# First recurrent layer: the order of softmax rows, masks, statistics, feed-forward and the first block of memory scores within a round

## The edit

The first memory block of round n+1 is computed in round n, ahead of `project_out`, and masked in round n, between the two halves of `share_q`; the first block of the first round comes ahead of the loop. VectorE takes `norm_stats` of the next round ahead of the softmax maxima, all of `turn_probs` ahead of the second mask and the feed-forward statistics, and `times_z` of the second half ahead of `take_v`. ScalarE loads one table that holds both exp and tanh where it loaded one for tanh and then, behind the tanh, one for exp and ln.

```diff
@@ TensorE
+            memory_scores(0, 0, 0)
             with pe.Fori(0, NSEQ // 2) as m:
...
                     pe.wait_ge(sz_taken, TILES * n + TILES)
-                    memory_scores(n, par, 0)
+                    pe.sem_inc(pe_step, 1)
                     own_scores()
                     memory_scores(n, par, 1)
...
                     denominators(n + 1, 1)
+                    memory_scores(n + 1, 1 - par, 0)
                     for a in range(TILES):
                         project_out(n, a)
@@ ScalarE
-                    load_gelu_tanh(nc)
+                    load_exp_tanh(nc)
                     for a in range(TILES):
                         act.wait_ge(sz_in_psum, TILES * n + a + 1)
                         v.activation(th[:, a, :], bank[:, ROW + a, 0:D], ACT.Tanh, scale=0.5).then_inc(th_ready, 1)
-                    load_exp_ln(nc)
@@ VectorE
+            mask_memory(0, 0)
             with dve.Fori(0, NSEQ // 2) as m:
...
+                    norm_stats(nc, c, s, n + 1)
                     for odd in range(2):
                         dve.wait_ge(scores_in_psum, 2 * n + odd + 1)
                         v.tensor_reduce(top[:, odd, :], dots(odd), AX, ALU.max)
...
-                    norm_stats(nc, c, s, n + 1)
-                    mask_memory(0)
                     norm_apply(nc, c, s, n + 1, False)
...
-                    mask_memory(1)
                     v.drain()
                     turn_probs(0)
+                    turn_probs(1).then_inc(probs_ready, 1)
+                    mask_memory(n, 1)
                     for a in range(TILES):
                         dve.wait_ge(gelu_done, TILES * n + a + 1)
                         v.bn_stats(hstats[:, a, :], h[:, a, :])
...
-                    turn_probs(1).then_inc(probs_ready, 1)
                     elu_plus_1(n + 1, 1 - par, 0)
+                    mask_memory(n, 2)
                     elu_plus_1(n + 1, 1 - par, 1)
-                    mask_memory(2)
                     times_z(n + 1, 1 - par, 0)
-                    mask_memory(3)
+                    mask_memory(n, 3)
                     elu_plus_1(n + 1, 1 - par, 2)
                     elu_plus_1(n + 1, 1 - par, 3)
+                    times_z(n + 1, 1 - par, 1)
                     for a in range(TILES):
                         take_v(n + 1, 1 - par, a)
-                    times_z(n + 1, 1 - par, 1)
                     share_q(n + 1, 1 - par, 0)
+                    mask_memory(n + 1, 0)
                     share_q(n + 1, 1 - par, 1)
```

More of the change, by code:

```diff
@@ L124, with load_exp_tanh @@
 GELU_TANH_SET = 10
+EXP_TANH_SET = 0
+def load_exp_tanh(nc):
+    nc.scalar.add_instruction(mybir.InstLoadActFuncSet(name=nc.get_next_instruction_name(),
+                                                       engine=mybir.EngineType.Activation,
+                                                       act_func_set_id=EXP_TANH_SET, ins=[], outs=[]))
 def load_gelu_tanh(nc):
@@ L469, in layer0 @@
         th_ready = sem("th_ready")
+        pe_step = sem("pe_step")
         sz_taken = sem("sz_taken")
@@ L606, in _ @@
                     turn_x(n + 1)
[L607 to L610, removed]
+                    for j in range(NCH0):
+                        project_qk(n + 1, 1 - par, j)
                     heads_out(n, par, 0)
@@ L771, in _, with mask_memory @@
                 take_v(0, 0, a)
+            def mask_memory(n, j):
+                dve.wait_ge(mem_scores, NCH0 * n + j + 1)
+                dve.wait_ge(out_done, NCH0 * n + j + NCH0 - 1)
+                v.tensor_tensor(memT[:, j % 2, :, :], bank[:, MEM:MEM + 2, 0:WIDE],
+                                c.mem_mask[:, :].unsqueeze(1).to_broadcast([P, 2, WIDE]), ALU.mult)\
+                    .then_inc(mem_masked, 1)
+            mask_memory(0, 0)
             with dve.Fori(0, NSEQ // 2) as m:
@@ L774, in _ @@
                     n = 2 * m + par
[L776 to L781, removed]
                     def turn_probs(odd):
```

## The program it belongs to

```python
def step(carry, inp):
    mem, z = carry
    sq = elu(q_s) + 1.0
    att_mem = sq @ mem / (sq @ z)
    sk = elu(k_s) + 1.0
    mem = mem + einsum('bhlk,bhlv->bhkv', sk, v_s)
    z = z + sk.sum(axis=-2, keepdims=True).transpose(0, 1, 3, 2)
    att_dot = softmax(einsum('bhik,bhjk->bhij', q_s, k_s) * scale, axis=-1)
    att = gate * att_mem + (1.0 - gate) * (att_dot @ v_s)
    return ((mem, z), att)
...
h = gelu(einsum('btd,hd->bth', x, absmean(W_fc)))
h = layernorm(h, ln_w, ln_b)
return einsum('bth,dh->btd', h, absmean(W_proj))
```

## Baseline

| what | value |
|---|---|
| median of 3 runs | 3066.57 us (3063.77 to 3068.05) |
| profiled execution, time and span | 3067.96 us, span 3065.1 us |
| busy share of the span | PE 82%, DVE 76%, ACT 56%, POOL 11% |
| busy tenths, slices 2 to 8 of 40, PE / DVE / ACT | 7 / 7 / 6 |
| granted clock, mean over the execution | 0.845 |
| first gelu (L685) of two rounds that follow each other | 429.79 and 463.82 us |

### One profiled run, no edit

How to read it: one execution, slowest core, us unless ns; L and a number is a source line. 1 busy time by engine, 2 the same in 40 slices (tenths; PEclk the granted TensorE clock), 3 DMA queues, 4 the chain that set the end, 5 groups by cost and what they waited for, 6 DMA issues and landing times. The chain is left out here.

```text
span 3065.1 us, 55428 instructions
## 1 busy us (share of the span) xinstructions
PE 2518.5 (82%) x18804; PEld 1909.3 (62%) x18804; DVE 2332.1 (76%) x6047; ACT 1725.6 (56%) x3461; POOL 323.5 (11%) x356
## 2 busy tenths in 40 slices
PE   1777777779999999977746888888888889888886
PEld 1555555557777777765544666666666666656665
DVE  2777777768888888867426888888888888888887
ACT  1666666656565556644334555656656556656554
POOL 0000000000000000003230111111111111111111
PEclk9989988989999999989875877777777777777777
DMA  7000000000000000020112334433333434433334
GB/s 212 1 0 0 0 0 0 0 1 1 1 0 1 0 1 0 1 74 14 40 54 63 94 90 104 104 86 81 84 90 91 104 91 104 99 82 84 83 88 113
DMA packets 86514, 163.66 MB, mean 53 GB/s; under 512 B 18856, under 2 KB 45616, under 8 KB 86320
## 3 DMA queue, kind: packets, MB, share of 16 engines
q0 software_dynamic: 20480, 62.93, 10.8%
q1 hardware_dynamic: 64640, 98.15, 9.9%
q10 hardware_dynamic: 1200, 0.27, 0.1%
HBM read 92.60 MB, written 9.99 MB: 33 GB/s over the span
## 5 line engine op out<-in xcount | busy, mean ns | idle before, releaser
L1124 ACT ACTIVATE b_neg<-b_neg,b_nmax 128x128 f32<-128x128 f32 (+1 forms) x512 | 190.9, 444 | 213.1 <-DVE b_nmax L1278 213.1
L2527 ACT ACTIVATE d_probs<-l_bank,w_b 128x256 f32<-128x256 f32 x512 | 210.7, 469 | 155.7 <-PE l_bank L2365 153.3
L2790 DVE TENSOR_TENSOR_SCAN d_state<-w,d_state 128x1024 f32<-128x1024 f32 x128 | 291.0, 2284 | 3.7 <-issue 3.3
L2365 PE MATMUL l_bank<-xnT,w_w 128*128 128x256 f32 x1024 | 245.1, 382 | 13.7 <-ACT d_probs L2527 13.7
L2376 PE MATMUL l_bank<-w_w,d_probs 128*128 128x128 f32 x2048 | 252.7, 276 | 0.0
L2376 PEld LDWEIGHTS l_bank<-w_w,d_probs 128*128 128x128 f32 x2048 | 244.9, 192 | 11.7 <-ACT d_probs L2527 5.3
L2295 PE MATMUL l_bank<-w 9*128 9x256 f32 x1040 | 208.7, 669 | 26.4 <-ACT w L2450 18.9
L94 POOL TENSOR_TENSOR ln_rstd<-ln_var_eps,minus_half 128x2 f32<-128x2 f32 x50 | 64.0, 1279 | 1503.3 <-DVE ln_var_eps L88 1503.3
L2489 ACT ACTIVATE w<-d_delta,d_negA 128x255 f32<-128x255 f32 x520 | 220.2, 499 | 0.0
L2365 PEld LDWEIGHTS l_bank<-xnT,w_w 128*128 128x128 f32 x1024 | 184.7, 190 | 40.4 <-ACT d_probs L2527 20.6
L2295 PEld LDWEIGHTS l_bank<-w 9*128 9x128 f32 x1040 | 123.5, 319 | 97.1 <-issue 31.5
(11 more groups left out here) (405 smaller groups left out, 5759.0 us busy)
## 6 DMA issues: line engine op xcount, KB each, us to landing
d_bct<-l_bc SPq DMA_DIRECT2D x132, 512.0 KB, 3.9
d_state<-d_state POOLq DMA_DIRECT2D x96, 512.0 KB, 6.5
d_state<-d_state POOLq DMA_DIRECT2D x32, 256.0 KB, 4.1
x_sorted<-x SPq DMA_DIRECT2D x1, 2560.0 KB, 16.6
w<-in_L_ffn_w_dram SPq DMA_DIRECT2D x1, 2048.0 KB, 9.5
w_w<-in_L_ffn_W_dram SPq DMA_DIRECT2D x1, 2048.0 KB
c2e_xg<-x_sorted SPq DMA_DIRECT2D x16, 128.0 KB
y_sorted<-c2e_yo SPq DMA_DIRECT2D x16, 128.0 KB, 1.8
```

The costliest lines, as they stand in the source:

```text
L1124: done = nc.scalar.activation(neg[:, slot, cols], neg[:, slot, cols], ACT.Exp, bias=nmax[:, slot, a:a + 1], scale=-1.0)
L2365: done = nc.tensor.matmul(bank[:, b, i * T:(i + 1) * T], w.w1[:, e, k * P:(k + 1) * P], x1T[:, :], start=True, stop=True)
L2527: done = v.activation(hid[:, e % 2, k, :], bank[:, b, i * T:(i + 1) * T], ACT.Gelu, bias=w.b1[:, e, k:k + 1])
L2790: done = v.tensor_tensor_scan(group, dA[i][:, g % (NG - 1), :, :].rearrange("p m t -> p (m t)"), group, 0.0, ALU.mult, ALU.add)
```

## Timing with the edit

Run time went down by 1.5%.

The changed kernel takes 3017.92 us (median of 4 runs, 3017.04 to 3020.41) against 3065.89 us before: a ratio of 0.9846 with a 95% interval of 0.9834 to 0.9859, or 48 us less. The prediction had the direction and a little over half of the size.

A forecast was written before the change was run, and what follows sets the result against it. No engine was taken as full: a chain crossing engines bounds the first layer's rounds, its largest hole at the turn. Net 1.7 us a round over 16 rounds, 27 us, gave 3040 us, range 3022 to 3059.

The forecast's parts named there:

- The wait that the forecast named: At the turn of each first-layer round, TensorE stands 3.3 us before the second memory block until VectorE masks the first.
- about 1.5 us reaches the division of the queries: Through the masks, about 1.5 us of the feed-forward rows' 3.0 us earlier start was to last to the queries' division.
- the order on VectorE: Eight transposes of 0.435 us and a 0.956 us mask before feed-forward statistics: normalisation no earlier or a microsecond later, ScalarE waiting.
- The start of the feed-forward products: At the turn, the feed-forward rows were to start near 458.7 us, 3.0 us earlier.
- The maxima: On VectorE at the turn, about 0.9 us later, behind statistics costing about as much as the idle 1.06 us there.
- The end of the round: The 0.92 us block moves before the closing products; earlier denominators and tanh table pay for it and leave 0.2 us.
- The dropped table load: The table load that the change drops was said to lie in idle time; no gain was given for it.

## Looking back

### Why the prediction had the direction and missed the size

The forecast was 3040 us, 3022 to 3059; 3018 was measured, below the range. The wait that the forecast named was there, and the change takes it away. What that brings was put too low.

**The main cause of the measured 48 us is that TensorE no longer stands 3.3 us for the first mask at the turn of each round: the feed-forward products start 2.86 us after the closing of the round before (its last products on VectorE) instead of 7.14, and 3.7 to 4.0 us of this lead reach the division of the queries.** At the end of the round 0.7 us is paid back, since the first memory block now stands there, and a round is 3.3 us shorter.

**The half clock behind the wait** was a second cost of the kernel before, and it overlaps with the first. There TensorE had the full clock when it began to wait, and then ran eight memory products in 1.65 us and four feed-forward records in 3.24 us, at a granted clock of 0.50 and 0.61. With three products that nothing reads put into that wait, the wait itself left as long as it was, these took 0.92 and 1.98 us, and the kernel was 29.5 us faster. In the changed kernel the clock is worth much less. In its last four rounds the feed-forward products, though not the memory block ahead of them, ran at half clock again and took 3.4 to 3.7 us, and these rounds were no more than 0.2 us longer than the others. So the 29.5 us are no share of the 48.

**The step that failed** is the term "about 1.5 us reaches the division of the queries". The following table counts in us from the end of the closing: 454.57 before, 419.56 after, and 481.52 for a round after with the half clock in the feed-forward products.

| step | before | after | after, half clock | predicted, and measured |
|---|---|---|---|---|
| softmax maxima start | 1.75 | 1.56 | 1.56 | 0.9 later; 0.2 earlier |
| feed-forward products start | 7.14 | 2.86 | 2.86 | 3.0 earlier; 4.3 earlier |
| feed-forward products end | 10.38 | 4.84 | 6.48 | length not in the sum; 1.3 shorter at full clock |
| normalisation of the feed-forward rows starts | 16.05 | 13.48 | 13.48 | same to 1 later; 2.6 earlier |
| division of the queries, first half | 28.24 | 24.22 | 24.50 | 1.5 earlier; 4.0 earlier |
| end of the closing | 34.08 | 30.75 | 30.93 | 1.7 earlier; 3.3 earlier |

Half of the start's gain was written off to the order on VectorE: with eight transposes and a mask ahead of the feed-forward statistics, the normalisation of those rows on ScalarE was to come no earlier than before. It came 2.6 us earlier. The statistics are hardly earlier, as was said (their variance is ready 12.5 us behind the closing before and 12.0 after), but before the change the normalisation did not wait for them. GpSimd had made its bias by 468.19 us, and ScalarE, busy with queries and keys, came to it at 470.62:

```profile
467.99 0.20 POOL L715 TENSOR_TENSOR a_hbias<-a_hneg,a_hrstd 128x2 f32<-128x2 f32 x1
...
470.62 1.50 ACT L663 ACTIVATE a_h<-a_h,a_hbias,a_hrstd 128x512 f32<-128x512 f32 x2
...
482.81 0.68 DVE L746 TENSOR_TENSOR a_pos<-a_pos,a_rden 128x512 f32<-128x512 f32 x1
```

So the normalisation could come 2.4 us sooner with the statistics as late as they were. After the change ScalarE is done with that work sooner and does wait for the bias, as was forecast, but only when these 2.4 us are used up:

```profile
432.81 0.19 POOL L722 TENSOR_TENSOR a_hbias<-a_hneg,a_hrstd 128x2 f32<-128x2 f32 x1
433.04 1.52 ACT L671 ACTIVATE a_h<-a_h,a_hbias,a_hrstd 128x512 f32<-128x512 f32 x2 [2.36 <-POOL a_hbias L722]
...
443.78 0.68 DVE L753 TENSOR_TENSOR a_pos<-a_pos,a_rden 128x512 f32<-128x512 f32 x1
```

This wait is also why the clock is worth little there: with the products 1.6 us slower the normalisation starts at the same 13.48 us, only ScalarE's wait is shorter:

```profile
495.00 1.52 ACT L671 ACTIVATE a_h<-a_h,a_hbias,a_hrstd 128x512 f32<-128x512 f32 x2 [1.24 <-POOL a_hbias L722]
...
506.02 0.68 DVE L753 TENSOR_TENSOR a_pos<-a_pos,a_rden 128x512 f32<-128x512 f32 x1
```

The start of the feed-forward products was put too late as well. The maxima were to come 0.9 us later behind the statistics of the next round, although these last about as long as the idle 1.06 us that they fill; and the own scores now start 0.10 us after the closing instead of 0.95. So the maxima came 0.2 us earlier.

**The order on VectorE** is no source of the gain where it moves the transposes. Putting the second mask back ahead of them, and the second four back behind the feed-forward statistics, gave 3014.9 us, no loss.

**The end of the round** was said to be 0.2 us shorter, the earlier denominators paying for the moved block. From the division of the queries to the end of the closing it is 0.7 us longer (5.84 before, 6.53 after). The 0.92 us of the block are gone from behind the closing, so that counted to the next own scores the end is 0.2 us shorter (6.92 and 6.68). The earlier denominators are worth more where the block is not in the way: with the division of the second half moved ahead of the values in the kernel before, and nothing else, the stretch to the closing was 4.3 us and the kernel 20 us faster. With the block ahead alone it was 6.9.

**The parts do not add up to shares of 48.** The block ahead alone gave 18 us: the wait moved on to the transposed probabilities, 2.0 us in a round, with the clock at 0.57 behind it in some. All of the change without the block gave 33 us, although a wait (2.3 us) and a low clock (3.52 us for the feed-forward records in one round) were still there. So putting the block back cost 16 us of the 48 and not 29.5: a round was 31.69 us there (15 rounds, 112.81 to 588.13), of which the end, from the division of the queries to the next own scores, took 5.14 (425.60 to 430.74) and the rest 26.55. In the changed kernel these are 6.64 to 6.68 and 24.1 to 24.3, so the block ahead saves about 2.3 us a round at the start and costs 1.5 at the end.

**The dropped table load** was said to lie in idle time. The trace agrees, with ScalarE idle 3.5 us after the tanh in the changed kernel and 2.65 us behind the load before. It is dropped in one round of each loop body only: in the other a load still stands ahead of the exponentials (L689, at 449.74 us in one round), and 2.4 us of idle time follow it. The tables were not tried alone, nor were the statistics ahead of the maxima, so what these two are worth stays open.

### What to carry to other kernels

Before a result is called late, look how long it lies ready in the old kernel before it is used: here it lay 2.4 us, and the work that uses it could move up by as much. Before a duration is carried from a trace into a sum, look at the granted clock of its stretch: the same four records took 3.24 us behind a wait of TensorE and 1.98 without it. To learn what the clock costs by itself, fill the wait with products that nothing reads and end them before the wait does. That price holds for the kernel it was measured in: in the changed kernel another chain ended later, and the same slow products cost 0.2 us a round at most. When several steps of one round are moved, find the next wait for each step before adding up what they bring.

### What the hardware showed that was not expected

In the kernel before, in every round from the second on, the granted clock was 1.00 when the wait began, and the eight memory products behind 3.3 us of standing ran at 0.50. Behind 2.3 us, with the block put back, eight memory products took just as long in most rounds, 1.65 us, and 1.2 to 1.5 in four. Behind 2.0 us, with the block ahead alone, the clock fell in some rounds and not in others.

In the changed kernel the clock stayed at 1.00 for 374 us, through twelve rounds, and then fell in each of the last four, in the feed-forward products. The waits of TensorE at the turn were the same as before: 1.10 us ahead of the own scores and 0.60 ahead of these products, at 419.66 and 422.42 us in a round at full clock as at 481.62 and 484.38 in a round where it fell. Why it fell there stays open.

The Trainium skill says, on the page "TensorE: Matmul & The Clock Gate", in Part 1, that the gate has two states, half rate when the engine has been idle and full rate once it has been busy. On the rates the trace agrees: 0.50 and 1.00 in the stretches above, and values between only where a stretch holds a change. On the idleness it agrees in the kernel before; in the last four rounds of the changed kernel the clock fell without a longer wait at the turn. In its section on the clock gate's oscillation the page tells of a loop whose wait returns with each tile, so that each tile starts at the low clock; in the kernel before, the products behind the wait ran at half clock in every round from the second on.

A float32 product of 128x512 is two records here. At full clock the six of three such products start 0.43 to 0.54 us apart and fill 2.84 us in all.
